# A two-layer graph network: the edge pass regrouped into five stages over eight groups of rows, the gate MLP on 1024 edges at a time, fewer and longer loads

### What is the reference?

```python
# layer 0: message, segment max, MLP
msgs = z[dst] @ Wd + z[src] @ Ws + edge_weight[:, None] * ww + bm
agg  = where(deg > 0, segment_max(msgs, dst), 0)
x    = layernorm(z + relu(z @ W1a + agg @ W1b + b1) @ W2 + b2)
# layer 1: attention over edges, M = 3 gates per edge
h  = x @ node_fc_W + node_fc_b
he = edge_attr @ edge_fc_W + edge_fc_b
a  = sum(h[src] * h[dst], -1)
t  = relu(einsum('ed,mdf->emf', he, rel_att_W1) + rel_att_b1)
g  = sigmoid(einsum('emf,mf->em', t, rel_att_W2) + rel_att_b2)
alpha, beta = seg_softmax(a, dst), seg_softmax(g, dst)
h_att = segment_sum(alpha * (h[src] @ node_att_W summed over k), dst) / 3
h_rel = segment_sum(sum over m of beta[:, m] * (h[src] @ rel_att_W[m]), dst) / 3
h_red = relu(concat([h_att, h_rel]) @ out_fc_W + out_fc_b)
gate  = sigmoid(x @ gate_W + gate_b)
out   = layernorm(x + gate * where(deg > 0, h_red, h) + (1 - gate) * x)
```

### Which lines change?

The edge pass holds eight groups of rows instead of four, and gathers the last four groups in a tail. TensorE's turn for group q is now: sums of q, weight transpose of q+1, spread of q+2, scores of q+3, row transposes of q+4. ScalarE and VectorE follow the same distances. Sums go to two pairs of PSUM banks in turn, transposed rows to one bank instead of two. The window bases come from a small ring in SBUF that transfers fill two groups at a time, the links are loaded once, the `rel` rows four groups at a time. The gate MLP handles 1024 edges in one step and loads eight groups of features at a time. `x1` and `xrow` are stored so that one partition's data is contiguous.

```diff
-NG = 4
+NG = 8
+TAIL = 4
@@ phase_runs, TensorE and ScalarE
-            def mlp(g):
+            def mlp(u):
...
-                        last = nc.tensor.matmul(bank[4 + n % 2 * 2 + h][:, 0:G4 // 2],
+                        last = nc.tensor.matmul(bank[4 + n % 2 * 2 + h][:, :],
...
-                act.dma_start(ea[:, g % NE, :], i["ea2"][g, :, :]).then_inc(eld[g % NE], 16)
+            def load(k):
+                s = k % 2
+                act.dma_start(ea[:, s * UC:(s + 1) * UC, :].rearrange("p s e -> p (s e)"), i["ea8"][k, :, :]
+                              ).then_inc(eld[s], 16)
@@ phase_edges
+        LEAD = 4
         def over_groups(eng, body):
+            for q in range(-LEAD, 0):
+                body(0, q, NG)
             last = iterations_but_one(eng, t)
             with eng.Fori(0, last) as it:
                 for q in range(NG):
                     body(it, q, NG + NG)
-            for q in range(NG):
-                body(last, q, NG)
+            for q in range(NG + TAIL):
+                body(last, q, NG + TAIL)
@@ TensorE
             def group(it, q, end):
-                if q + 1 < end:
-                    scores(it, q + 1)
-                sums(it, q)
-                if q + 1 < end:
-                    spread(it, q + 1)
-                if q + 2 < end:
-                    turn_rows(it, q + 2)
-                if q + 1 < end:
-                    turn_weights(it, q + 1)
+                if q >= 0:
+                    sums(it, q)
+                if 0 <= q + 1 < end:
+                    turn_weights(it, q + 1)
+                if 0 <= q + 2 < end:
+                    spread(it, q + 2)
+                if 0 <= q + 3 < end:
+                    scores(it, q + 3)
+                if q + 4 < end:
+                    turn_rows(it, q + 4)
@@ ScalarE
             def group(it, q, end):
-                if q + 2 < end:
-                    windows(it, q + 2)
-                    penalty(it, q + 2)
-                    copy_rows(it, q + 2)
-                if q + 1 < end:
-                    weigh(it, q + 1)
+                if q + 4 < end:
+                    copy_rows(it, q + 4)
+                    windows(it, q + 4)
+                    penalty(it, q + 4)
+                if 0 <= q + 1 < end:
                     copy_weights(it, q + 1)
+                if 0 <= q + 2 < end:
+                    weigh(it, q + 2)
@@ VectorE
             def group(it, q, end):
-                base = group_bases(nc, t, mybir.EngineType.DVE, it, q)
-                if q + 1 < end:
-                    lowest(it, q + 1)
-                    picks(it, q + 1)
+                if 0 <= q + 3 < end:
+                    lowest(it, q + 3)
+                    picks(it, q + 3)
+                if 0 <= q + 1 < end:
                     gate_weights(it, q + 1)
-                    references(it, q + 1)
-                add_windows(it, q, base)
...
+                if 0 <= q + 2 < end:
+                    references(it, q + 2)
+                if q >= 0:
+                    add_windows(it, q)
+                if 0 <= q < end - NG:
+                    next_indices(it, q)
@@ SyncE, in phase_tables
-            sp.wait_ge(back, 16)
-            sp.dma_start(t["base_row"][0:1, 0:JP], d["base"].rearrange("(a n) -> a n", a=1)).then_inc(back, 16)
@@ SyncE, in phase_nodes1
-                sp.dma_start(x1[c % 3][:, 0:z, :], rows_of(d["x1"], c, z)).then_inc(hl[c % 3], 16)
+                sp.dma_start(x1[c % 3][:, 0:z, :].rearrange("p b f -> p (b f)"), d["x1"][c, :, 0:n]).then_inc(hl[c % 3], 16)
```

More of the change, by code:

```diff
@@ L56 @@
 EPS = 1e-5
-MAXIT = -(-(NT + -(-N // W)) // IJ)
-assert MAXIT * IJ + IJ <= JP and NBLK == CB * NCH and NT < PAD_DST
+MINIT = -(-(NT - TAIL * GJ) // IJ)
+MAXIT = -(-(NT + -(-N // W) - TAIL * GJ) // IJ)
+assert MAXIT * IJ + TAIL * GJ <= JP and NBLK == CB * NCH and NT < PAD_DST
 class Count:
@@ L109, in tensors @@
     t = {}
-    t["ident"] = sb("ident", [P, P])
+    t["shift_ident"] = sb("shift_ident", [P, 1 + P])
+    t["ident"], t["shift"] = t["shift_ident"][:, 1:1 + P], t["shift_ident"][:, 0:P]
     t["ones"] = sb("ones", [P, P])
-    t["iota_w"] = sb("iota_w", [P, GJ, W])
-    t["base_row"] = sb("base_row", [1, JP + IJ], I32)
+    t["iota_w"] = sb("iota_w", [P, W])
     t["nit"] = sb("nit", [P, 2], I32)
-    t["src_col"] = sb("src_col", [P, JP + IJ], I32)
+    t["src_col"] = sb("src_col", [P, JP], I32)
     t["rel_col"] = sb("rel_col", [P, JP])
@@ L208, in _ @@
             c.add(nc.gpsimd.iota(jnum, [[P, JC]], base=0, channel_multiplier=1, allow_small_or_imprecise_dtypes=True))
-            c.add(nc.gpsimd.iota(t["iota_w"][:, :, :], [[0, GJ], [1, W]], base=0, channel_multiplier=0,
+            c.add(nc.gpsimd.iota(t["iota_w"][:, :], [[1, W]], base=0, channel_multiplier=0,
                                  allow_small_or_imprecise_dtypes=True))
-            c.add(nc.gpsimd.memset(t["src_col"][:, JP:], 0))
-            c.add(nc.gpsimd.memset(t["base_row"][:, JP:], 0))
             c.add(nc.gpsimd.iota(t["iota_r"][:, :], [[1, P]], base=0, channel_multiplier=0,
@@ L216, in _ @@
                                  allow_small_or_imprecise_dtypes=True))
[L217 to L221, removed]
+            assert c.n == 9
             pool.wait_ge(stt, 16)
@@ L257, in _ @@
             sp.dma_start(jrow(d["stop"]), stop).then_inc(flat, 16)
-            sp.dma_start(jrow(d["rel"]), rel).then_inc(flat, 16)
+            for j in range(GJ):
+                sp.dma_start(d["rel"][j, :].rearrange("(c q e) -> q c e", c=JC, e=P), rel[j:P:GJ, :, :]
+                             ).then_inc(flat, 16)
             sp.dma_start(d["link"].rearrange("(c p e) -> p c e", p=P, e=2), linkt).then_inc(flat, 16)
-            sp.wait_ge(flat, (1 + 1 + 5) * 16)
+            sp.wait_ge(flat, (1 + 1 + 3 + GJ + 1) * 16)
             sp.wait_ge(bst[0], 16 * (NCH - NCH // 2))
             sp.wait_ge(bst[1], 16 * (NCH // 2))
-            sp.wait_ge(back, 32)
+            sp.wait_ge(back, 16)
         @block.vector
@@ L335, in _ @@
         def _(pe):
-            pe.wait_ge(cst, 13)
+            pe.wait_ge(cst, 9)
             def product(c):
@@ L385, with group_bases @@
 CH_BASE = CH_TJ + 13 + 1
-def group_bases(nc, t, eng_type, it, q):
+def group_bases(nc, ring, eng_type, q):
+    at = q % NG * GJ
     _, v = nc.values_load_multi_w_load_instructions(
[L391 to L399, removed]
+        ring[0:1, at:at + GJ], engines=[eng_type], min_val=0, max_val=N,
         skip_runtime_bounds_check_because="the table's entries are held to at most N when it is made")
@@ L404, in iterations, with gather_rows @@
 def iterations(eng, t):
-    return eng.value_load(t["nit"][0:1, 0:1], min_val=NT // IJ, max_val=MAXIT)
+    return eng.value_load(t["nit"][0:1, 0:1], min_val=MINIT, max_val=MAXIT)
 def iterations_but_one(eng, t):
-    return eng.value_load(t["nit"][0:1, 1:2], min_val=NT // IJ - 1, max_val=MAXIT - 1)
-def gather_rows(nc, pool, t, table, idx, rows, idx_ready, slot_free, gathered, stored=None, ahead=False):
+    return eng.value_load(t["nit"][0:1, 1:2], min_val=MINIT - 1, max_val=MAXIT - 1)
+def gather_rows(nc, pool, t, table, idx, rows, idx_ready, rows_used, gathered):
     nit = iterations(pool, t)
@@ L418, in group @@
         pool.wait_ge(idx_ready, it * NG + (q + 1))
[L419 to L422, removed]
+        pool.wait_ge(rows_used, it * NG + (q + 1))
         hold(pool)
@@ L431, in gather_rows @@
             group(it, q)
-    if ahead:
-        group(nit, 0)
+    for q in range(TAIL):
+        group(nit, q)
 RG = 6
@@ L438 @@
 HB = 3
-NE = 16
+NE = 8
+NEC = -(-PG // NE)
+UNITS = PG // 2
+UC = NE // 2
+assert PG == 2 * UNITS and NE == 2 * UC
 MARK_AT, SEL_AT, COUNT_AT, STEP = 2, 0, 7, 2
@@ L464, in phase_runs @@
         hst = new_sems(*[f"b_runs_stored{s}" for s in range(HB)])
-        eld = new_sems(*[f"b_features_loaded{s}" for s in range(NE)])
+        eld = new_sems("b_even_features_loaded", "b_odd_features_loaded")
         gst = new_sems(*[f"b_gates_stored{s}" for s in range(2)])
@@ L470, in phase_runs @@
         H = cb(HB * ST16 * P).rearrange("p (k f) -> p k f", f=P)
-        rt = [[cb(G4) for _ in range(M)] for _ in range(2)]
+        other = Carve(t["gate_col"][:, :, :].rearrange("p a b -> p (a b)"))
+        rt = [[c(2 * G4) for _ in range(M)] for c in (cb, other)]
         idx = ca(EP, I32)
@@ L583, in mlp, with dots @@
                     for h in range(2):
-                        last = nc.tensor.matmul(bank[4 + n % 2 * 2 + h][:, 0:G4 // 2],
+                        last = nc.tensor.matmul(bank[4 + n % 2 * 2 + h][:, :],
                                                 wf[h * DE:(h + 1) * DE, m * P:(m + 1) * P],
-                                                ea[h * DE:(h + 1) * DE, g % NE, :], start=True, stop=True)
+                                                ea[h * DE:(h + 1) * DE, u % (2 * UC), :], start=True, stop=True)
                     last.then_inc(tm, 1)
[L589 to L593, removed]
```

(165 more changed lines are left out.)

129 lines of the change are left out of this document (49 added, 80 removed).

### Where does the old version spend its time?

One profiled execution on the slowest core, in us unless ns is written; L12 is line 12 of the kernel. 1 busy time (PEld: TensorE's weight loads), 2 busy tenths in 40 slices (PEclk: granted clock), 3 DMA queues, 4 the chain that ended last, 5 costly groups with the idle time before them and its releaser, 6 DMA issues. The chain is left out here.

```text
span 2700.0 us, 43405 instructions
## 1 busy us (share of the span) xinstructions
PE 1765.0 (65%) x9778; PEld 1099.8 (41%) x9778; DVE 1471.0 (54%) x5787; ACT 1058.2 (39%) x2775; POOL 1622.7 (60%) x1707
## 2 busy tenths in 40 slices
PE   4377677776777767367014777777777777776765
PEld 4133233222333333245003555555555555555632
DVE  4456556554444444233474666666666666666435
ACT  1145454454555556111105433334433434343222
POOL 1577777777777777510104666676666666666332
PEclk7699999998998999566555777667767667777687
DMA  6464444444443443211311222222222222222212
GB/s 217 135 217 127 141 128 126 136 132 123 132 136 123 126 144 110 64 51 46 107 42 42 60 58 59 58 59 59 59 59 59 59 58 59 58 59 59 62 55 65
DMA packets 209340, 247.92 MB, mean 92 GB/s; under 512 B 64534, under 2 KB 171151, under 8 KB 202848
## 3 DMA queue, kind: packets, MB, share of 16 engines
q0 software_dynamic: 52960, 109.91, 16.3%
q1 hardware_dynamic: 125124, 110.00, 12.3%
q10 hardware_dynamic: 31164, 26.91, 3.4%
HBM read 173.87 MB, written 72.81 MB: 91 GB/s over the span
## 5 line engine op out<-in xcount | busy, mean ns | idle before, releaser
L426 POOL DMA_INDIRECT d_region<-d_h,d_region x784 | 754.2, 962 | 364.1 <-issue 214.9
L519 POOL DMA_INDIRECT acc<-d_src_product,b_region x784 | 760.8, 970 | 277.7 <-issue 221.9
L764 DVE SCALAR_TENSOR_TENSOR acc<-b_region,acc 128x128 f32<-128x128 f32 x784 | 271.5, 346 | 457.3 <-DMA acc<-d_src_product,b_region 457.2
L673 ACT ACTIVATE acc<-banks,b_region 128x512 f32<-128x512 f32 x588 | 383.4, 685 | 329.7 <-PE banks L584 281.4
L584 PE MATMUL banks<-acc,b_region 64*128 64x256 f32 x2352 | 374.7, 425 | 150.2 <-ACT acc L673 145.7
L1378 PE MATMUL banks<-d_region 128*128 128x128 f32 x1568 | 349.9, 393 | 77.3 <-DVE acc L1560 74.9
L584 PEld LDWEIGHTS banks<-acc,b_region 64*128 64x128 f32 x2352 | 202.9, 194 | 398.7 <-ACT acc L673 227.0
L1378 PEld LDWEIGHTS banks<-d_region 128*128 128x128 f32 x1568 | 296.4, 282 | 141.0 <-DVE acc L1560 137.5
L1441 ACT ACTIVATE d_region<-banks 128x512 f32<-128x512 f32 x196 | 117.0, 597 | 518.5 <-PE banks L1360 514.1
L1560 DVE TENSOR_TENSOR acc<-acc,banks 128x160 f32 x784 | 252.4, 322 | 85.3 <-PE banks L1380 1.4
L775 DVE SCALAR_TENSOR_TENSOR acc<-acc,b_region 128x128 f32<-128x128 f32 x784 | 270.4, 345 | 0.2 <-DVE acc L764 0.2
(11 more groups left out here) (293 smaller groups left out, 2304.2 us busy)
## 6 DMA issues: line engine op xcount, KB each, us to landing
d_runs<-acc SPq DMA_DIRECT2D x49, 1024.0 KB, 4.7
acc<-ea ACTq DMA_DIRECT2D x196, 128.0 KB, 2.1
acc<-d_src_product,b_region POOLq DMA_INDIRECT x784
d_region<-d_rel SPq DMA_DIRECT2D x196, 64.0 KB
d_region<-d_h,d_region POOLq DMA_INDIRECT x784
acc<-xT SPq DMA_DIRECT2D x7, 448.0 KB, 6.2
d_src_product<-acc SPq DMA_DIRECT2D x7, 448.0 KB, 4.7
d_gates<-acc ACTq DMA_DIRECT2D x196, 6.0 KB
```

The lines of the kernel that those rows point to most:

```text
L426: pool.indirect_dma_start(rows[:, s, :], None, table, bass.IndirectOffsetOnAxis(idx[:, s:s + 1], 0)).then_inc(gathered[q], 16)
L519: pool.indirect_dma_start(rows[:, s, j, :], None, d["B"], bass.IndirectOffsetOnAxis(idx[:, k:k + 1], 0)).then_inc(gat[s], 16)
L673: nc.scalar.activation(halves(rt[g % 2][m]), two(4 + (M * g + m) % 2 * 2, 0, G4 // 2), ACT.Relu, bias=bf[:, m:m + 1]).then_inc(ra, 1)
L764: nc.vector.scalar_tensor_tensor(rows[:, s, j, :], wwb, wgt[:, k:k + 1], rows[:, s, j, :], ALU.mult, ALU.add).then_inc(ch, 1)
```

### How fast was the old version?

| | |
|---|---|
| time, median of 3 runs | 2699.86 us (2693.73 to 2701.14) |
| profiled execution's own time, its span | 2701.76 us, 2700.0 us |
| TensorE, matmul: busy | 1765.0 us (65%) |
| VectorE busy | 1471.0 us (54%) |
| ScalarE busy | 1058.2 us (39%) |
| GpSimd busy | 1622.7 us (60%) |
| edge pass, 1700 to 2300 us: groups (row copies) | 107, so 5.61 us each |
| the same, granted TensorE clock | 0.69 of full speed |
| the same, busy of 600 us: TensorE, VectorE, ScalarE, GpSimd | 433.6, 385.4, 240.1, 410.9 us |
| first gather pass, 300 to 600 us: granted clock, GpSimd busy of 300 us | 0.97, 227.8 us |

### Faster or slower?

New time over old: 1.0277, so slower.

The changed kernel takes 2772.12 us (median of 8 runs, 2763.42 to 2778.11) against 2698.35 us before (8 runs, 2693.18 to 2701.14): ratio 1.0277, 95% interval 1.0261 to 1.0293. It is slower by 2.8%, and the time lies above the stated range.

A forecast was written before the change was run, and what follows sets the result against it. Edge pass bound by the TensorE-ScalarE loop at the slow clock (6.05 us) and GpSimd at the fast (4.94 us): mean 5.53 against 5.61 us, 16 us less, plus 8 us from loads; predicted 2676 us, range 2590 to 2765.

The forecast's parts named there:

- the ring: Edge pass: TensorE's and ScalarE's turns follow in a row, so a period cannot be shorter than both, 6.05 us at slow clock.
- strongest way to the other side: Edge pass: long TensorE pause keeps the clock slow throughout, period 6.05 us, kernel about 2770 us; chance of slower 0.35.
- the 6.05 us reckoned: Edge pass at the slow clock: period from TensorE's estimated 4.35 us plus ScalarE's estimated 1.7 us.
- the share of time at the fast clock: Edge pass: rises from some 39% to 45%, as less is left idle at the fast clock.
- its 5.53: Edge pass: mean period in us with 45% of the time fast, against 5.61 us before; 16 us less.
- TensorE's slow turn: Edge pass, slow clock: 3.67 us from first sum to last row transpose, plus 0.7 us scores and weight transpose, 4.35 us.
- The floor: Edge pass: GpSimd's own work and issue gaps, 4.94 us a group, bound the period; VectorE needs much the same.
- GpSimd's wait: Edge pass: 149.2 us waiting for VectorE to refill the index, which eight groups on chip take away.
- the gate MLP is off the path: First gather pass: paced by GpSimd, 760.8 us of gathers and 221.9 us of issue against 12.5 us wait on VectorE.
- The estimated 8 us from longer loads and a dropped reload: Longer loads and the dropped base reload: an estimated 8 us saved.

### Why was the prediction wrong?

**The main cause.** The new order closes a ring between TensorE and ScalarE. TensorE's turn begins with the sums and ends with the row transposes; ScalarE copies those rows first and the weights for the next sums last. In the changed kernel TensorE waited for those weights 169.4 us of a 600 us stretch, 1.69 us of each 6.00 us group, where a group took 5.61 us before. At the slow clock that pause lengthens the turn directly, and it went with a lower clock: 0.59 of full speed in that stretch against 0.69 before. With the weights copied first on ScalarE, everything else left, the kernel took 2643.43 us instead of 2772.12 us, and with the row transposes first on TensorE 2636.64 us, both below the 2698.35 us of before (2692.18 us beside those runs). With the ring left closed and three products put into the pause whose results nobody uses, the clock was 0.97 and the time 2612.64 us. So the slowdown is the ring and the slow clock that it brings with it; opening the ring, or lifting the clock, is each enough to undo it.

**The ring was foreseen.** The prediction named it, put the pause at 1.7 us (1.73 us in a timed turn) and gave the outcome with a slow clock throughout as its strongest way to the other side, about 2770 us. It took that for the less likely case. That this figure lies so near the measured 2772.12 us is in part luck: the clock was not slow throughout (18% of the time was fast), while a slow turn took 6.30 us and not the 6.05 us reckoned, and the two errors largely cancel. Its own terms, 0.44 us more for each of 196 groups and 8 us less for the longer loads, give 2778 us.

**The step that failed: the share of time at the fast clock.** The prediction let the clock rise a little, from 39% of the time at the upper level to 45%, "as less is left idle at the fast clock". It fell, to 18%. The 45% stood on no row. The prediction reckoned what stays idle once the clock is fast, and not what the ring leaves idle in a slow turn. The turns from sums to sums between 1700 and 2300 us, sorted by the record of the granted clock into those wholly at the lower level (slow) and wholly at the upper one (fast), show the difference (means, us):

| kernel | granted clock of the stretch | slow turns: number, period, TensorE idle | fast turns: number, period, TensorE idle |
|---|---|---|---|
| before | 0.69 | 25, 5.82, 1.08 | 4, 4.88, 1.98 |
| changed | 0.59 | 51, 6.36, 1.79 | 4, 4.53, 1.98 |
| changed, weights first on ScalarE | 0.78 | 12, 5.47, 0.90 | 27, 5.18, 2.63 |
| changed, row transposes first on TensorE | 0.75 | 19, 5.55, 0.98 | 23, 5.14, 2.59 |
| changed, three products added | 0.97 | none | 105, 5.07, 1.54 |

In the first four kernels the clock is the lower, the longer TensorE stands idle in its slow turns; the mean pause does not tell them apart (1.69 us a group in the changed kernel, 1.76 us with the weights first). That idle time is the cause, and does not only go with the clock, the last row shows, where the order stayed and only the pause was filled. The table also shows that at the fast clock the ring was not the limit: the changed kernel's four fast turns took 4.53 us, less than GpSimd's 4.94.

What the clock cost can be weighed by a share f of the time at 4.94 us a group and the rest at the slow period: the mean is 1 / (f / 4.94 + (1 - f) / slow). The prediction's 45% and 6.05 us give 5.49 us so (5.55 us if f is a share of the groups; its 5.53 comes out of neither exactly). 45% with the measured slow period of 6.30 us gives 5.61 us, and 18% gives 6.00, the measured mean. So of the 0.51 us the clock makes up the larger part: 0.39 us with the slow period corrected first, 0.32 us with the clock corrected first (18% with 6.05 gives 5.82). The formula is coarse: with the table's 4.53 and 6.36 us in place of 4.94 and 6.30 it gives 5.93 us at 18%.

The Trainium skill, "TensorE: Matmul & The Clock Gate", section "What's actually happening", says that the clock gate is set by how busy the engine has lately been; the two kernels that differ only by the products in the pause and the wait ahead of them agree (0.59 and 0.97). Its section "Loop structure matters more than you think" shows a copy out of PSUM on another engine as harmless to the clock, in a loop whose next matmuls follow immediately. That condition is not met here: the next sums wait for a copy out of PSUM that stands behind three other pieces of ScalarE's work, and the clock was 0.59.

**A term that was off in size: TensorE's slow turn.** Estimated at 4.35 us from the first sum to the last transpose, with scores and weight transpose taken as 0.7 us, it measured 4.57 us, so the slow period is 6.30 us and not 6.05. By the formula above this is the rest, 0.11 to 0.19 us.

**The floor held, a little above its number.** The prediction set 4.94 us a group as GpSimd's floor and took VectorE to need much the same. In the kernel with three products added, whose clock was 0.97, a group took 5.17 us: VectorE set the period, and GpSimd's own gathers and issue filled 583.0 of 600 us.

**GpSimd's wait did not go away.** The prediction had eight groups of rows on chip remove the 149.2 us that the edge pass's gathers wait for refilled indices. That wait fell only to 96.4 us, and the gathers then waited 127.7 us for rows that the sums had not yet used: room on chip gave nothing while the consumer was late.

**The other parts.** That the gate MLP is off the path was right: the first gather pass kept its 760 to 767 us of gathers and 222 us of issue. The estimated 8 us from longer loads and a dropped reload are not to be seen: the last phase lasted 152.1 us against 152.7, and all that comes before the edge pass ended 5.6 us later. Four kernels with the same code up to there began the edge pass anywhere from 1408.0 to 1420.4 us, so these 5.6 us are not put down to the change.

### What carries over to other kernels?

When a pipeline is reordered, follow one buffer from engine to engine and back: if the last piece of one engine's turn is the first that the other needs, and the last piece of the other's is the first that the one needs, the two turns add up however many groups lie on chip. Put the piece that the partner's next turn begins with at the head of the list, not behind work that hangs on the partner's last piece. And cost a TensorE pause twice: once as time, and once as the clock at which the rest of the turn will run; look for it in the turns at the slow clock, since the mean pause hid the difference here.

### What did the runs show of the hardware that was not expected?

More work made the kernel faster: three added 128x128 fp32 products a group raised the granted clock from 0.59 to 0.97 and took 159.5 us off. TensorE's busy time hardly tells the two apart, 419.9 and 426.3 us of 600, since slow matmuls also count as busy; the instruction counts, 2510 and 3610, do. The kernel with a mean pause of 1.69 us in each turn of 6.00 us spent 82% of the time at the lower level; the one that copies the weights first, with a mean pause of 1.76 us in 5.26 us, spent 44% there. In the turns at the lower level their idle times are 1.79 and 0.90 us.
